# The start of a local-attention layer: two tiles projected together, the next layer's inputs shifted during the feed-forward, and the layer loop of two engines written out

## The chip, the core and the metric

One core of a Trainium2 chip runs the whole program in one launch. The metric is the device time of one execution in microseconds (us). The engines are TensorE (PE; its weight loads are PEld), VectorE (DVE), ScalarE (ACT), GpSimd (POOL) and SyncE (SP), each with its own in-order instruction stream; they order themselves by semaphores. PSUM has eight banks of 128 partitions x 512 floats.

## What is computed

The input is x (16 sequences x 256 tokens x 128 features, fp32). Four residual blocks follow one another, each closed by a layer norm: a linear attention, a two-layer local transformer, a causal attention with 16 heads, and a mixture of 8 experts. The change lies in the second, the local transformer. One of its two layers, cut to what matters:

```python
h = shift_token(x)              # features 64..127 are those of the token before
q, k, v = split(h @ wqkv, 3)    # 8 heads of 64
q = l2norm(q) * qs;  k = l2norm(k) * ksc
q, k = rotary_xpos(q, k)        # q*cos*scale + rotate_half(q)*sin*scale, likewise k
x = x + local_attention(q, k, v) @ wo        # windows of 64, looking back one window
h = (norm(shift_token(x)) * lg + lb) @ w1 + b1
a, g = split(h, 2)
x = x + (a * gelu(g)) @ w2 + b2
```

Layer 1 takes layer 0's x as its input.

## The kernel before

The local transformer is one block of code (`local_transformer`, L428 on). In it every engine but SP goes over the two layers with a hardware loop (`pe.Fori(0, LAYERS)` at L733, `pool.Fori` at L594, `act.Fori` at L861, `dve.Fori` at L1003). A sequence has 256 tokens, so two tiles of 128 tokens (`TILES = 2`), and 8 heads, so four head pairs. For a layer each engine calls `over_local` (L411): `start(layer)`, then `slot` for each sequence and head pair (8 slots written out, a hardware loop over six rounds of 8 slots at L418, 8 more written out), then `drain`. The feed-forward of the layer comes after it: a loop that normalises (L738) and a loop over 8 blocks of 512 tokens (L755 on PE, L882 on ACT, L1015 on DVE).

Per tile of a sequence the work ahead of the scores is a chain over four engines:

- POOL `shift` (L545, L548): copies x of a sequence into `h_fea[u]`, the second half of the features one token later. It needs x of layer l, written by the feed-forward of the layer before.
- PE `project` (L623): h times the q and k columns of wqkv, q into bank 0 and k into bank 1. It waits until `rotate_q` and `unit_k` have read the tile before out of these banks.
- ACT `square` (L780): squares of both banks, into the one buffer `sq`.
- DVE `sums` (L911, L913): sums of squares per head into `ss`.
- ACT `roots` (L786, L787): inverse norms into `root[j]`.
- DVE `unit_k` (L918): k times its inverse norm, from bank 1 into `k_unit`; DVE `rotate_q` (L921, L923): the two products of the rotation of q, from bank 0.
- POOL `rotate_k` (L553, L555, L556): the same for k, from `k_unit`.
- PE `turn_rotated` (L632): transposes q into bank 5 and k into bank 7; ACT `take_rotated` (L791) copies bank 5 out, DVE `take_rotated` (L928) bank 7.
- PE `values` (L639): v of both tiles through banks 5 and 7, copied by `take_values` (L795 on ACT, L932 on DVE).

In a layer's first slots this chain has no other work beside it. `start` of PE does tile 0 (project, turn), then tile 1 (project, turn), then the values, then it projects tile 0 of sequence 1. `start` of ACT and DVE does tile 0 to its end, tile 1 to its end, then the values, then the squares, sums and roots of sequence 1's tile 0. Slot 0 goes on with `rotate_q` of that tile on DVE ahead of `maxima(0)`, and `turn_rotated` of it on PE. The feed-forward uses banks 0 to 5 for its products and bank 6 for its result; PE issues the last product of a block (L763) once all three `hid` of it are there, so after banks 0 to 5 have been read. DVE writes the layer's x at L1022 (`ffn_written`). `rot`, the buffer of the rotated tiles, is the feed-forward's input `hn` too. At the end of a layer PE waits for the last L1022 (L765) and jumps back to L733; POOL waits for the same at the loop's head (L595) and then shifts.

Of the kernel before, what the change touches and what calls it, by code (L numbers as in the profile page):

```python
# [10 lines left out]
ALU = mybir.AluOpType  # L11
# [416 lines left out]
def local_transformer(nc, M, dram):  # L428

    ctx = ExitStack()  # L430
    with ctx:
# [77 lines left out]

        def exists(at, p, lag):  # L510
            return at is None or at * PAIRS + p >= lag
# [21 lines left out]
        def _(pool):  # L533
# [31 lines left out]
            def start(l):  # L565
                for s in range(2):
                    shift(l, s, s)
                pool.wait_ge(h_ready, C + 2 * l * SEQ + 4)
                for j in range(TILES):
                    rotate_k(l, 0, 0, j)  # L570
# [23 lines left out]
            with pool.Fori(0, LAYERS) as l:  # L594
                pool.wait_ge(ffn_written, C + l * NBLK)  # L595
                gate(pool, spare)
                over_local(pool, start, slot, drain, l)
# [11 lines left out]
        def _(pe):  # L609
# [7 lines left out]
            def project(l, s, u, j):  # L617
                if j == 0:
                    pe.wait_ge(h_ready, C + 2 * (l * SEQ + s) + 2)
                pe.wait_ge(q_rotated, C + tile(l, s, j))  # L620
                pe.wait_ge(k_unit_ready, C + tile(l, s, j))
                for part in range(2):
                    last = mm(bank(part), h_fea[u][:, j * P:(j + 1) * P], M.b_wqkv[:, l, part * INNER:(part + 1) * INNER], start=True, stop=True)  # L623
                last.then_inc(qk_made, 1)
# [59 lines left out]
            def start(l):  # L684
                five.at(l * FIVE_USES)
                two.at(l * TWO_USES)
                for j in range(TILES):
                    project(l, 0, 0, j)
                    turn_rotated(l, 0, j)
                values(l, 0, 0)  # L690
                project(l, 1, 1, 0)
# [41 lines left out]
            with pe.Fori(0, LAYERS) as l:  # L733
# [31 lines left out]
                pe.wait_ge(ffn_written, C + f0 + NBLK)  # L765
                gate(pe, spare)

        @block.scalar
        def _(act):
# [7 lines left out]
            def square(l, s, j):  # L777
                act.wait_ge(qk_made, C + tile(l, s, j) + 1)
                act.wait_ge(summed, C + tile(l, s, j))
                a(sq[:, :].rearrange("p (b n) -> p b n", b=2), M.psum[:, 0:2, :], ACT.Square).then_inc(squared, 1)  # L780
# [36 lines left out]
            def start(l):  # L817
                five.at(l * FIVE_USES)
                for j in range(TILES):
                    square(l, 0, j)  # L820
                    roots(l, 0, j)
                    take_rotated(0, j)
                take_values(0)
                square(l, 1, 0)
                roots(l, 1, 0)
# [63 lines left out]
        def _(dve):  # L889
# [25 lines left out]
            def unit_k(l, s, j):  # L915
                dve.wait_ge(rooted, C + tile(l, s, j) + 1)
                dve.wait_ge(k_rotated, C + tile(l, s, j))
                v.tensor_tensor(by_head(k_unit[:, :]), by_head(bank(1)), heads_wide(root[j][:, LO_H:], LO_D), ALU.mult).then_inc(k_unit_ready, 1)  # L918

            def rotate_q(l, s, j):  # L920
                v.tensor_tensor(by_head(rot_q[j][:, 0, :]), by_head(bank(0)), table(l, 0, j), ALU.mult)  # L921
                for t in range(2):
                    last = v.tensor_tensor(half_heads(rot_q[j][:, 1, :], t), half_heads(bank(0), 1 - t), table_half(l, 1, j, t), ALU.mult)  # L923
# [33 lines left out]
            def start(l):  # L957
                two.at(l * TWO_USES)
                for j in range(TILES):
                    sums(l, 0, j)  # L960
                    unit_k(l, 0, j)
                    rotate_q(l, 0, j)
                    take_rotated(0, j)
# [1483 lines left out]
```

## Time and profile before

| | |
|---|---|
| median of 3 runs | 2127.44 us (2125.37 to 2128.54) |
| the profiled execution | 2126.66 us, of which the trace spans 2124.8 us |
| PE busy | 1806.1 us (85% of the span) |
| DVE, ACT, POOL busy | 1300.6, 1113.9 and 978.7 us |
| mean granted clock of TensorE | 0.937 of full speed |

The local transformer lies at about 206 to 1232 us of the span: layer 0 from 212, its feed-forward from 628, layer 1 from 719, its feed-forward from 1140. The rows below give for each instruction its start in us from the span's start, its length and, in square brackets, how long its engine stood idle before it and what ended that. "x4" is a merged row of four instructions; its length is then busy time of all four.

### The profile page before, as it was taken

What the parts mean: (1) busy time and instruction counts of PE and PEld (TensorE: products, weight loads), DVE (VectorE), ACT (ScalarE), POOL (GpSimd) and SP (SyncE); (2) the same over time, 40 slices, a digit from 0 to 9 for tenths busy, and PEclk for the clock granted to TensorE, in tenths of its full rate; (3) what the DMA queues carried; (4) which work ended last, traced back from release to release, by engine and by line L of the source; (5) the groups of instructions that cost most, each with busy time, mean ns of one, the idle gap of its engine ahead of it and who ended that gap; (6) DMA issues with size and microseconds to landing.
All of it is one profiled execution on the core that took longest, in us unless ns stands there. A gap on an engine that the chain in (4) does not pass through costs nothing. (4 is left out here: it accounts for less than half of the span.)

```text
span 2124.8 us, 43098 instructions
## 1 busy us (share of the span) xinstructions
PE 1806.1 (85%) x11614; PEld 1227.0 (58%) x11615; DVE 1300.6 (61%) x3761; ACT 1113.9 (52%) x3629; POOL 978.7 (46%) x1371
## 2 busy tenths in 40 slices
PE   4665689999989779999998968999999999979990
PEld 2544355655553345556554436767667677758880
DVE  3777466666643356666663334777676667767675
ACT  3443366666653246666665225665565556634445
POOL 0000345454520044454543028687787777854342
PEclk9776799999999889999999969999999999989995
DMA  3001995000000000000000020000000000002213
GB/s 116 25 25 34 132 136 64 0 0 0 0 6 0 12 1 1 0 0 0 0 0 1 0 84 1 4 10 6 9 8 6 11 6 7 11 25 60 56 51 124
DMA packets 67469, 54.84 MB, mean 26 GB/s; under 512 B 6656, under 2 KB 61312, under 8 KB 66816
## 3 DMA queue, kind: packets, MB, share of 16 engines
q1 hardware_dynamic: 62976, 44.38, 11.8%
q0 software_dynamic: 4352, 8.95, 1.3%
q8 instruction: 42, 0.69, 0.1%
q14 instruction: 99, 0.81, 0.1%
HBM read 42.28 MB, written 28.48 MB: 33 GB/s over the span
## 5 line engine op out<-in xcount | busy, mean ns | idle before, releaser
L553 POOL TENSOR_TENSOR b_rot<-b_k_unit,b_tables 128x512 f32<-128x512 f32 x64 | 81.6, 1275 | 345.7 <-DVE b_k_unit L918 203.2
L632 PE MATMUL banks<-ident,b_rot 128*128 128x128 f32 x1024 | 147.6, 293 | 61.5 <-DVE b_rot L923 37.4
L808 ACT ACTIVATE b_prob<-banks,b_neg,b_q_scale 128x128 f32<-128x128 f32 x256 | 115.8, 452 | 118.9 <-DVE b_neg L954 118.9
L632 PEld LDWEIGHTS banks<-ident,b_rot 128*128 128x128 f32 x1024 | 118.2, 149 | 92.2 <-issue 55.5
L623 PE MATMUL banks<-b_wqkv,b_h 128*128 x256 | 127.2, 621 | 14.7 <-POOL b_h L548 8.0
L1673 DVE TENSOR_REDUCE c_neg<-banks 128x1 f32<-128x128 f32 x256 | 72.4, 283 | 105.0 <-PE banks L1404 88.6
L660 PE MATMUL banks<-ident,b_prob 128*128 128x128 f32 x768 | 112.3, 282 | 21.8 <-ACT b_v L795 20.8
L810 ACT ACTIVATE b_prob<-banks,b_neg,b_q_scale 128x192 f32<-128x192 f32 x256 | 128.8, 503 | 0.0
L952 DVE TENSOR_REDUCE b_mx<-banks 128x2 f32<-128x256 f32 x128 | 53.8, 421 | 118.2 <-PE banks L652 118.2
L1315 POOL TENSOR_SCALAR c_prob<-c_prob,c_inv_sum 128x128 f32<-128x128 f32 x128 | 77.1, 603 | 102.7 <-DVE c_inv_sum L1679 102.1
L1556 ACT ACTIVATE c_prob<-banks,c_neg 128x128 f32<-128x128 f32 x128 | 46.9, 366 | 146.0 <-DVE c_neg L1674 146.0
L1316 POOL TENSOR_SCALAR c_prob<-c_prob,c_inv_sum 128x256 f32<-128x256 f32 x128 | 118.2, 923 | 0.0
L1427 PE MATMUL banks<-c_prob_t,c_v 128*64 128x256 f32 (+1 forms) x1024 | 112.2, 340 | 3.2 <-issue 2.3
L2189 POOL DMA_INDIRECT expert_answers<-d_y,d_x_row x72 | 69.0, 958 | 99.1 <-ACT d_y L2006 96.8
L672 PE MATMUL banks<-b_prob_t,b_v 128*64 128x256 f32 (+1 forms) x1024 | 111.5, 339 | 2.2 <-ACT b_o_fea L815 2.2
L562 POOL TENSOR_TENSOR b_prob<-b_prob,b_inv_sum 128x256 f32<-128x256 f32 x128 | 78.5, 614 | 75.1 <-DVE b_inv_sum L944 68.4
L1684 DVE COPY c_prob_t<-banks 128x384 f32<-128x384 f32 x128 | 71.3, 557 | 67.5 <-PE banks L1414 61.3
L660 PEld LDWEIGHTS banks<-ident,b_prob 128*128 128x128 f32 x768 | 81.9, 141 | 52.7 <-ACT b_v L795 29.0
L1674 DVE TENSOR_REDUCE c_neg<-banks 128x1 f32<-128x256 f32 x256 | 106.3, 415 | 0.0
L563 POOL TENSOR_TENSOR b_prob<-b_prob,b_inv_sum 128x384 f32<-128x384 f32 x128 | 105.9, 827 | 0.0
L780 ACT ACTIVATE b_sq<-banks 128x1024 f32<-128x1024 f32 x64 | 65.5, 1023 | 67.6 <-PE banks L623 67.6
L928 DVE COPY b_k_fea<-banks 128x512 f32<-128x512 f32 x64 | 44.3, 692 | 88.9 <-PE banks L632 88.9
(354 smaller groups left out, 5365.3 us busy)
## 6 DMA issues: line engine op xcount, KB each, us to landing
expert_rows<-in_pad SPq DMA_DIRECT2D x8, 2064.0 KB, 43.2
d_x_row<-expert_rows SPq DMA_DIRECT2D x72, 64.5 KB, 1.8
d_w<-in_d_w SPq DMA_DIRECT2D x2, 2048.0 KB, 11.6
x_fea<-in_x_fea SPq DMA_DIRECT2D x16, 128.0 KB, 2.2
x_tok<-in_x SPq DMA_DIRECT2D x16, 128.0 KB, 2.2
out_x<-d_res SPq DMA_DIRECT2D x8, 256.0 KB, 2.3
b_wqkv<-in_b_wqkv SPq DMA_DIRECT2D x1, 1536.0 KB, 8.4
d_w<-in_c_w SPq DMA_DIRECT2D x1, 1536.0 KB, 11.2
```

What stands on the lines that cost most here:

```text
L553: nc.gpsimd.tensor_tensor(by_head(rot_k[j][:, 0, :]), by_head(k_unit[:, :]), table(l, 2, j), ALU.mult)
L562: nc.gpsimd.tensor_tensor(own[:, :, 0:P], own[:, :, 0:P], heads_wide(inv[:, :, 0], P), ALU.mult)
L563: nc.gpsimd.tensor_tensor(own[:, :, PW - S1:PW], own[:, :, PW - S1:PW], heads_wide(inv[:, :, 1], S1), ALU.mult).then_inc(normed, 1)
L623: last = mm(bank(part), h_fea[u][:, j * P:(j + 1) * P], M.b_wqkv[:, l, part * INNER:(part + 1) * INNER], start=True, stop=True)
L632: last = mm(bank(b)[:, c * P:(c + 1) * P], src[:, w, c * P:(c + 1) * P], M.ident[:, :], is_transpose=True, start=(w == 0), stop=(w == 1))
L660: last = nc.tensor.transpose(bank(b)[:, t * P:(t + 1) * P], prob[c % 4][:, k, t * P:(t + 1) * P], M.ident[:, :])
L672: last = mm(bank(6)[rows, j * P:TOK], v_tok[u][:, j, vc], prob_t[p % 2][k][:, j * TOK:j * P + TOK], start=(j == 0), stop=(j == TILES - 1))
L808: a(own_p[:, k, 0:P], bank(b)[:, 0:P], ACT.Exp, bias=own_n[:, k, 0:1], scale=q_scale[u][:, 0, 2 * p + k:2 * p + k + 1], accum_out=own_s[:, ...
L810: a(own_p[:, k, PW - S1:PW], bank(b)[:, P:P + S1], ACT.Exp, bias=own_n[:, k, 1:2], scale=q_scale[u][:, 1, 2 * p + k:2 * p + k + 1], accum_ ...
L1316: nc.gpsimd.tensor_scalar(own[:, P:PW], own[:, P:PW], inv_sum[p % 2][:, k, 1:2], None, ALU.mult).then_inc(S["normed"], 1)
L1427: last = mm(bank(OUT)[rows, j * P:TOK], v_tok[u][:, j, vc], prob_t[p % 2][k][:, j * TOK:j * P + TOK], start=(j == 0), stop=(j == TILES - 1))
L1674: v.tensor_reduce(neg[p % 2][k][:, 1:2], bank(b)[:, P:PW], AX, ALU.max, negate=True).then_inc(S["neg_ready"], 1)
```

## The change

- PE and POOL no longer loop over the layers in hardware; the two layers are written out. ACT and DVE keep their loops.
- PE projects both tiles of a layer's first sequence one behind the other, tile 0 into banks 0 and 1, tile 1 into banks 2 and 3 (`FIRST = (0, 2)`), before it transposes tile 0. It no longer waits for the end of the feed-forward before the projections, but behind them (`ffn_written` ahead of the first `turn_rotated`). It projects tile 0 of sequence 1 between the transposes of tile 0 and of tile 1, and no longer behind the values.
- ACT squares tile 1 ahead of taking tile 0's rotated q. DVE sums tile 1 ahead of taking tile 0's rotated k.
- POOL shifts the first two sequences of layer 1 as soon as block 0 of layer 0's feed-forward is written (512 tokens, those two sequences), and waits for the whole feed-forward only ahead of `rotate_k`.

```diff
@@ gpsimd
             def start(l):
+                if l > 0:
+                    pool.wait_ge(ffn_written, C + (l - 1) * NBLK + 1)
                 for s in range(2):
                     shift(l, s, s)
                 pool.wait_ge(h_ready, C + 2 * l * SEQ + 4)
+                pool.wait_ge(ffn_written, C + l * NBLK)
+                gate(pool, spare)
                 for j in range(TILES):
                     rotate_k(l, 0, 0, j)
...
-            with pool.Fori(0, LAYERS) as l:
-                pool.wait_ge(ffn_written, C + l * NBLK)
-                gate(pool, spare)
+            for l in range(LAYERS):
                 over_local(pool, start, slot, drain, l)
@@ tensor
-            def project(l, s, u, j):
+            def project(l, s, u, j, base=0, behind=0):
                 if j == 0:
                     pe.wait_ge(h_ready, C + 2 * (l * SEQ + s) + 2)
-                pe.wait_ge(q_rotated, C + tile(l, s, j))
-                pe.wait_ge(k_unit_ready, C + tile(l, s, j))
+                pe.wait_ge(q_rotated, C + tile(l, s, j) - behind)
+                pe.wait_ge(k_unit_ready, C + tile(l, s, j) - behind)
                 for part in range(2):
-                    last = mm(bank(part), ...
+                    last = mm(bank(base + part), ...
...
                 for j in range(TILES):
-                    project(l, 0, 0, j)
-                    turn_rotated(l, 0, j)
+                    project(l, 0, 0, j, FIRST[j], j)
+                pe.wait_ge(ffn_written, C + l * NBLK)
+                turn_rotated(l, 0, 0)
+                project(l, 1, 1, 0, 0, 1)
+                turn_rotated(l, 0, 1)
                 values(l, 0, 0)
-                project(l, 1, 1, 0)
...
-            with pe.Fori(0, LAYERS) as l:
+            for l in range(LAYERS):
                 over_local(pe, start, slot, drain, l)
...
-                pe.wait_ge(ffn_written, C + f0 + NBLK)
-                gate(pe, spare)
@@ scalar
-                for j in range(TILES):
-                    square(l, 0, j)
-                    roots(l, 0, j)
-                    take_rotated(0, j)
+                square(l, 0, 0)
+                roots(l, 0, 0)
+                square(l, 0, 1, FIRST[1])
+                take_rotated(0, 0)
+                roots(l, 0, 1)
+                take_rotated(0, 1)
@@ vector
-                for j in range(TILES):
-                    sums(l, 0, j)
-                    unit_k(l, 0, j)
-                    rotate_q(l, 0, j)
-                    take_rotated(0, j)
+                sums(l, 0, 0)
+                unit_k(l, 0, 0)
+                rotate_q(l, 0, 0)
+                sums(l, 0, 1)
+                take_rotated(0, 0)
+                unit_k(l, 0, 1, FIRST[1])
+                rotate_q(l, 0, 1, FIRST[1])
+                take_rotated(0, 1)
```

## Rows read from the trace of the kernel before

**Rows 1.** The page, part 1: busy time of each engine.
```profile
PE 1806.1 (85%) x11614; PEld 1227.0 (58%) x11615; DVE 1300.6 (61%) x3761; ACT 1113.9 (52%) x3629; POOL 978.7 (46%) x1371
```
**Rows 2.** Stretches: start:end, length, busy us of each engine, granted clock, DMA share, GB/s.
```profile
722.00:723.00 1.00, 0.00 (x0) 0.00 (x0) 0.00 (x0) 0.00 (x0) 0.47 (x2) 0.98 0.90 308
...
740.00:741.00 1.00, 1.00 (x3) 0.19 (x1) 0.00 (x0) 0.00 (x0) 0.00 (x0) 0.98 0.00 0
...
780.00:1100.00 320.00, 294.16 (x1970) 188.20 (x1970) 209.13 (x479) 204.94 (x657) 159.56 (x242) 1.00 0.00 0
```
**Rows 3.** Timeline: end of layer 0's feed-forward, first projection of layer 1.
```profile
716.14 2.92 PE L763 MATMUL banks<-b_hid,b_w 128*128 128x512 f32 x6
...
719.13 1.28 ACT L862 ACT_TABLE_LOAD   x1 [2.03 <-issue]
719.22 0.75 DVE L1022 SCALAR_TENSOR_TENSOR xb<-banks,b_cols,xb 128x512 f32 x1 [1.34 <-PE banks L763]
...
720.40 0.39 POOL L545 COPY b_h<-xb 64x256 f32 x1 [99.27 <-DVE xb L1022]
...
725.77 3.77 PE L623 MATMUL banks<-b_wqkv,b_h 128*128 x4 [6.71 <-issue]
...
729.66 1.02 ACT L780 ACTIVATE b_sq<-banks 128x1024 f32<-128x1024 f32 x1 [9.25 <-PE banks L623]
730.72 1.22 DVE L911 TENSOR_REDUCE b_ss<-b_sq 128x16 f32<-128x1024 f32 x1 [10.75 <-ACT b_sq L780]
```
**Rows 4.** Lines L733, L1003, L418: sequencer instructions, ns min/median/max, first to last start.
```profile
L733 PEldq COMPARE_BRANCH  x1: 5031/5031/5031, 720.3 to 720.3; - x1
...
L1003 DVEq COMPARE_BRANCH  x1: 56/56/56, 719.5 to 719.5; - x1
L1003 DVEq FUSED_REGOPS  x1: 88/88/88, 722.4 to 722.4; - x1
...
L418 PEldq COMPARE_BRANCH  x6: 76/208/227, 338.1 to 578.4; - x6
```
**Rows 5.** Timeline: layer 1 from its first unit_k to the first slots.
```profile
732.84 0.69 DVE L918 TENSOR_TENSOR b_k_unit<-banks,b_root 128x512 f32<-128x512 f32 x1 [0.69 <-ACT b_root L787]
...
734.93 3.73 PE L632 MATMUL banks<-ident,b_rot 128*128 128x128 f32 x16 [5.38 <-DVE b_rot L923]
...
736.37 0.19 POOL L556 COPY b_q_scale<-b_root 128x8 f32<-128x8 f32 x1
...
736.93 0.60 ACT L791 ACTIVATE b_q_fea<-banks 128x512 f32<-128x512 f32 x1 [4.21 <-PE banks L632]
...
738.46 2.67 PE L623 MATMUL banks<-b_wqkv,b_h 128*128 x4
738.70 0.69 DVE L928 COPY b_k_fea<-banks 128x512 f32<-128x512 f32 x1 [3.91 <-PE banks L632]
...
749.77 2.13 PE L639 MATMUL banks<-b_wqkv,b_h 128*128 x4
...
753.74 1.02 ACT L780 ACTIVATE b_sq<-banks 128x1024 f32<-128x1024 f32 x1 [2.06 <-PE banks L623]
...
754.79 1.22 DVE L911 TENSOR_REDUCE b_ss<-b_sq 128x16 f32<-128x1024 f32 x1 [2.16 <-ACT b_sq L780]
...
759.00 3.67 PE L632 MATMUL banks<-ident,b_rot 128*128 128x128 f32 x16 [4.35 <-DVE b_rot L923]
```
**Rows 6.** Timeline: the same places at the start of layer 0.
```profile
213.94 3.77 PE L623 MATMUL banks<-b_wqkv,b_h 128*128 x4 [8.01 <-POOL b_h L548]
...
218.89 1.22 DVE L911 TENSOR_REDUCE b_ss<-b_sq 128x16 f32<-128x1024 f32 x1 [6.92 <-ACT b_sq L780]
...
242.86 1.22 DVE L911 TENSOR_REDUCE b_ss<-b_sq 128x16 f32<-128x1024 f32 x1 [2.16 <-ACT b_sq L780]
```
**Rows 7.** Timeline of PE: projection and transposes of a tile at the full clock.
```profile
261.21 1.09 PE L632 MATMUL banks<-ident,b_rot 128*128 128x128 f32 x8 [0.49 <-DVE b_prob_t L936]
262.14 1.88 PE L623 MATMUL banks<-b_wqkv,b_h 128*128 x4
```

More of the change, by code:

```diff
@@ L508, in two_before @@
             return l * TWO_USES + (3 if at == 0 else 8 if at == 1 else 8 * s - 1)
+        FIRST = (0, 2)
         def exists(at, p, lag):
@@ L615, in _ @@
             turned = [[None, None], [None, None]]
-            def project(l, s, u, j):
+            def project(l, s, u, j, base=0, behind=0):
                 if j == 0:
                     pe.wait_ge(h_ready, C + 2 * (l * SEQ + s) + 2)
-                pe.wait_ge(q_rotated, C + tile(l, s, j))
-                pe.wait_ge(k_unit_ready, C + tile(l, s, j))
+                pe.wait_ge(q_rotated, C + tile(l, s, j) - behind)
+                pe.wait_ge(k_unit_ready, C + tile(l, s, j) - behind)
                 for part in range(2):
-                    last = mm(bank(part), h_fea[u][:, j * P:(j + 1) * P], M.b_wqkv[:, l, part * INNER:(part + 1) * INNER], start=True, stop=True)
+                    last = mm(bank(base + part), h_fea[u][:, j * P:(j + 1) * P], M.b_wqkv[:, l, part * INNER:(part + 1) * INNER], start=True, stop=True)
                 last.then_inc(qk_made, 1)
@@ L775, in _, with square @@
             act.wait_ge(tables_ready, READY)
-            def square(l, s, j):
+            def square(l, s, j, base=0):
                 act.wait_ge(qk_made, C + tile(l, s, j) + 1)
                 act.wait_ge(summed, C + tile(l, s, j))
-                a(sq[:, :].rearrange("p (b n) -> p b n", b=2), M.psum[:, 0:2, :], ACT.Square).then_inc(squared, 1)
+                a(sq[:, :].rearrange("p (b n) -> p b n", b=2), M.psum[:, base:base + 2, :], ACT.Square).then_inc(squared, 1)
             def roots(l, s, j):
@@ L913, in sums, with unit_k, rotate_q @@
                 v.tensor_scalar(ss[:, :], ss[:, :], 1e-24, None, ALU.max).then_inc(summed, 1)
-            def unit_k(l, s, j):
+            def unit_k(l, s, j, base=0):
                 dve.wait_ge(rooted, C + tile(l, s, j) + 1)
                 dve.wait_ge(k_rotated, C + tile(l, s, j))
-                v.tensor_tensor(by_head(k_unit[:, :]), by_head(bank(1)), heads_wide(root[j][:, LO_H:], LO_D), ALU.mult).then_inc(k_unit_ready, 1)
-            def rotate_q(l, s, j):
-                v.tensor_tensor(by_head(rot_q[j][:, 0, :]), by_head(bank(0)), table(l, 0, j), ALU.mult)
+                v.tensor_tensor(by_head(k_unit[:, :]), by_head(bank(base + 1)), heads_wide(root[j][:, LO_H:], LO_D), ALU.mult).then_inc(k_unit_ready, 1)
+            def rotate_q(l, s, j, base=0):
+                v.tensor_tensor(by_head(rot_q[j][:, 0, :]), by_head(bank(base)), table(l, 0, j), ALU.mult)
                 for t in range(2):
-                    last = v.tensor_tensor(half_heads(rot_q[j][:, 1, :], t), half_heads(bank(0), 1 - t), table_half(l, 1, j, t), ALU.mult)
+                    last = v.tensor_tensor(half_heads(rot_q[j][:, 1, :], t), half_heads(bank(base), 1 - t), table_half(l, 1, j, t), ALU.mult)
                 last.then_inc(q_rotated, 1)
```

## The prediction

> **What bounds the kernel now.** I read the page's busy times first. PE is busy 85% of the span and no other engine over 61% [rows 1]; in the middle of a layer PE is at 294 of 320 us and its granted clock is full [rows 2]. The change leaves that stretch as it is. Next I read the timeline where a layer begins, because all the diff's edits lie there. Layer 1's start is one chain over all engines: PE's last feed-forward product begins at 716.14, the first projection not before 725.77, and the sums of tile 0 at 730.72 [rows 3]. From there each step waits for the one before (PE stood 5.38 us before tile 0's transposes), down to the sums of sequence 1's tile 0 at 754.79, on which the first maxima and the next transposes at 759.00 hang [rows 5]. Nothing else ends these waits, and every engine's stream passes through them, so what this chain loses the program loses. Layer 0's start is the same chain: sums at 218.89, sums of the next sequence at 242.86 [rows 6]. Last I read the branch rows, for why PE starts at 725.77: the x it waits for was done at 719.97 (719.22 + 0.75), POOL's first shift of two copies was through by 721.44, but the branch back to the loop's head took 5.031 us from 720.3 [rows 3, 4].
>
> **Part 1: layer 1's projections come earlier.** The shifts leave the chain. PE no longer waits for L1022 nor jumps back, and its next waits (shift done, q and k of the last tile read) have long been met. In the loop, products L763 that begin at t are followed by the next block's after 2.76 us (an estimate from the six at 0.43 us steps and their 2.92 us of busy time). So the projection of tile 0 begins at 716.14 + 2.76 = 718.9. The clock is still full there, and a projection takes 1.88 us at it [rows 7], not 3.77 as at the half clock [rows 3]: done at 720.8, tile 1's at 722.5. ACT's table load ends at 720.41, so it hides and the square begins at 720.9 (before: 725.77 + 3.77 + 0.12) and ends at 721.95. DVE could sum at 721.95, but it keeps its loop: its branch is at 719.5 and its first register instruction behind it at 722.4 [rows 4]. That is next late in place of PE; the sums begin at 722.5. Gain over 730.72: **8.2 us**. Without the cover of DVE's jump it would be 8.8; if DVE's jump took as long as PE's did (719.5 + 5.0), it would be 6.2.
>
> **Part 2: tile 1 begins before tile 0 is through (both layers).** Call the start of tile 0's sums S. Unchanged offsets, from the rows of layer 1 (S = 730.72) [rows 3, 5]: unit_k S+2.1, tile 0's transposes of q S+4.2, its rotate_k done S+5.85, ACT takes q until S+6.8, PE's next projection S+7.7, DVE takes k from S+8.0 to S+8.7. What is new:
> - Square 1 follows roots 0 on ACT and ends by about S+3.1; its projection is done by then (in layer 0 at the latest 3.77 us after the first, at S+2.6). Sums 1 follows rotate_q 0 on DVE at S+4.1 and takes 1.4 us with its second instruction. Both lie in waits of their engines, cost nothing, and are done at S+5.5, before ACT is free at S+6.8.
> - Roots 1 (two of 0.22 us) end at S+7.3. So unit_k 1 waits only for DVE's taking of k 0: S+8.6. Rotate_q 1 follows and ends 2.0 us after unit_k's start, as for tile 0 (732.84 to 734.8): S+10.6. Rotate_k 1 ends 3.72 us after unit_k's start (732.84 to 736.56) [rows 5]: S+12.35.
> - Sequence 1's projection sits on PE between the transposes, from S+7.7 for about 2.6 us [rows 5]: until S+10.3, before q 1 is there at S+10.6. It costs nothing; if rotate_q 1 came 0.5 us earlier it would begin to.
> - Q 1 is transposed at S+10.7 and k 1 at S+12.5. The clock rises about 9.3 us after S (740.0 - 730.7 [rows 2]), as PE is busy in the same way until then, so these take 1.09 us each [rows 7], and the values begin at S+13.4. Before it was 749.77, S+19.05: **5.65 us** sooner.
> - Before, the square of sequence 1's tile 0 began 3.97 us after the values (753.74 - 749.77), as its projection stood behind them [rows 5]. Now the projection is long done and ACT's taking of v 0 is ahead of it: v 0's product ends 1.0 us after the values' start, the copy takes 0.6, so it begins at +1.75; **2.2 us** sooner. DVE's copy of v 1 ends at S+16.2 and the square at S+16.1, so the sums begin at S+16.2 instead of S+24.0 (242.86 - 218.89 = 23.97; 754.79 - 730.72 = 24.07) [rows 5, 6].
>
> Part 2 gives 23.97 - 16.2 = 7.8 us in layer 0 and 24.07 - 16.2 = 7.85 in layer 1. From these sums on, slot 0 has its old distances.
>
> **Moved or added at no cost.** POOL's four shifts of 0.39 us now run near 665, where POOL idles (99.27 us before 720.40 [rows 3]); no engine waits for them there, and if they held DVE up one for one, it would be 1.6 us once. POOL's new wait for the feed-forward is met at 720.0, before its first rotate_k (S+3.1); behind it stand only the rotations. PE's new wait for it, ahead of the first transposes, is met before 722.5; behind it everything of PE is queued, but q 0 comes only at S+4.2. SP's queue is untouched. Registers that held the layer become constants; an estimate of 0 to 1 us either way. Sums 1 runs beside rotate_k 0, which no row shows; if it held POOL up for its whole 1.22 us, each layer's k 0, and so unit_k 1, would come 1.2 us later: 2.4 us in all. I take 0, because its end has slack of 1.3 us and DVE's and POOL's work overlaps elsewhere in the chain without longer rows.
>
> **The sum**, against the profiled execution: 2126.66 - 8.2 - 7.8 - 7.85 = 2102.8. The median lies 0.8 above that execution, so 2127.44 - 23.85 = **2103.6**.
>
> **A rule against it.** PE's inner loop of 8 slots turns back in 0.21 us [rows 4], though by the counts of the long stretch a turn of 48 us holds about 296 matmuls and as many weight loads [rows 2]. The Trainium skill's "Runtime: NRT & Kernel Launch", section "Instruction fetch mechanics", says that an instruction is there without delay only in the current two-page window (256 instructions a page) and that a taken branch out of it waits for a fetch. By its letter these turns would each stall; the trace disagrees, at 0.21 us. It agrees for L733, at 5.03 us.
>
> **Rivals.**
> 1. *PE's wait for code stays.* The branch cost may be the price of reaching code that PE has not run lately, and layer 1's written-out code is new. Then 5.0 us come behind the loop's end at 718.1: first projection at 723.1 + 0.5, at the half clock since it fell at 722.96 [rows 2], square at 727.5, sums at 728.55. Part 1 gives 2.2 instead of 8.2: 2109.6. For it: 5.03 us once paid. Against it: the fall out of the inner loop of 8 slots takes 0.076 us [rows 4]. Chance 12%.
> 2. *The clock stays up in gaps that I have cold.* PE stands 4.2 us before tile 0's transposes (722.5 to 726.7) and 4.0 before the next sequence's; the clock fell 3.9 us after PE's end at 719.06. Full clock would give about 0.9 on tile 0's transposes (3.73 for 16 against 2 x 1.09, the first half hidden by rotate_k) and up to 1.6 on the next: 5 us over two layers, 2098.6. Against it: both gaps are over 3.9 us. Chance 12%.
> 3. *Only part of it comes through.* If unit_k 1 or the first slots wait for something that doesn't move, part 2 shrinks; were it lost altogether, 2127.4 - 8.2 = 2119.2. Chance 5%.
> 4. *The change does not do what it says*: DVE's jump hides PE's gain and the two-tile order only reorders waits; within 4.2 us of before, 2125. Chance 3%.
> 5. *Slower: the inner loop's turns begin to stall.* Place: PE's branch at L418, 5 taken turns a layer. Price: 5.03 instead of 0.21 us, 4.8 a turn, if the written-out code lies so that a turn's first instructions are gone when it ends. From 5 such turns of 10 it outweighs the gain; all 10 give 2103.6 + 48.2 = 2151.8. Against it: a turn's length doesn't change. Chance 4%.
>
> **The numbers.** The forecast has 64%, its own range is 2100.5 to 2107 (2.4 and 1.6 us of unknown holds above, the register estimate and a little clock below). To reach 8 in 10 the range takes in rivals 1 and 2: **2098.5 to 2110.5**. About 0.2% (4.2 us) is what a measurement of this kernel can tell from no change: faster 93%, same 3%, slower 4%.
>
> **What would show it.** In the changed kernel's timeline: L623 right behind L763 at 718.9 less layer 0's gain (711.1), eight matmul rows without idle time and no long branch on PE; L911 of layer 1 about 11.4 us behind that; a second L911 4.1 us behind the first; values 13.4 and the third L911 16.2 us behind S in both layers. The layer's middle should keep 48 us a turn. A PE gap of 5 us before L623 shows rival 1, transposes of 1.09 us right behind S+4.2 rival 2. The prediction is wrong if S does not move ahead of the jumps, or if the distance from the first to the third sums stays near 24 us.

## The result and the profile after

| | before | after |
|---|---|---|
| median | 2127.99 us (2125.37 to 2130.75, 4 runs) | 2102.77 us (2101.67 to 2103.85, 4 runs) |
| profiled execution, and its span | 2126.66, 2124.8 | 2102.61, 2100.5 |
| mean granted clock | 0.937 | 0.941 |

The ratio is 0.9881, interval 0.9864 to 0.9898: 25.2 us faster (21.7 to 28.9 by the interval), where 23.85 were forecast; the time, 2102.77 us, is 0.8 under the forecast 2103.6. The page's first row of after, beside [rows 1]:

```profile
PE 1800.0 (86%) x11614; PEld 1223.8 (58%) x11615; DVE 1299.0 (62%) x3761; ACT 1115.3 (53%) x3629; POOL 977.9 (47%) x1371
```

The counts of instructions are the same. PE is busy 6 us less. In the two stretches where the layers start it does the same instructions (58 and 65) in 15.5 and 16.6 us instead of 18.3 and 21.3, at a mean granted clock of 0.83 and 0.92 instead of 0.69 and 0.74. The rest of the gain is waiting that has gone. In after's code L627 is a tile's projection (L623 before), L636 the transposes of a rotated tile (L632), L643 the values (L639), L769 the last feed-forward product (L763), L784 the square (L780), L917 the sums (L911), L924 unit_k (L918). After's timeline where layer 1 begins answers to [rows 3, 5]; columns as there (start, length, engine, line, what, idle time before):

```profile
707.29 2.92 PE L769 MATMUL banks<-b_hid,b_w 128*128 128x512 f32 x6
...
710.05 3.60 PE L627 MATMUL banks<-b_wqkv,b_h 128*128 128x512 f32 x8
...
710.38 0.75 DVE L1031 SCALAR_TENSOR_TENSOR xb<-banks,b_cols,xb 128x512 f32 x1 [1.34 <-PE banks L769]
...
712.05 1.02 ACT L784 ACTIVATE b_sq<-banks 128x1024 f32<-128x1024 f32 x1 [0.45 <-PE banks L627]
...
713.63 1.22 DVE L917 TENSOR_REDUCE b_ss<-b_sq 128x16 f32<-128x1024 f32 x1 [2.50 <-ACT b_sq L784]
...
717.86 1.21 DVE L917 TENSOR_REDUCE b_ss<-b_sq 128x16 f32<-128x1024 f32 x1
...
718.04 3.35 PE L636 MATMUL banks<-ident,b_rot 128*128 128x128 f32 x16 [4.39 <-issue]
...
721.23 1.88 PE L627 MATMUL banks<-b_wqkv,b_h 128*128 128x512 f32 x4
...
722.04 0.68 DVE L924 TENSOR_TENSOR b_k_unit<-banks,b_root 128x512 f32<-128x512 f32 x1
...
724.03 1.09 PE L636 MATMUL banks<-ident,b_rot 128*128 128x128 f32 x8 [0.92 <-DVE b_rot L929]
...
725.71 1.09 PE L636 MATMUL banks<-ident,b_rot 128*128 128x128 f32 x8 [0.59 <-POOL b_q_scale L558]
...
726.64 2.07 PE L643 MATMUL banks<-b_wqkv,b_h 128*128 128x512 f32 x4
...
728.20 1.02 ACT L784 ACTIVATE b_sq<-banks 128x1024 f32<-128x1024 f32 x1
...
729.36 1.21 DVE L917 TENSOR_REDUCE b_ss<-b_sq 128x16 f32<-128x1024 f32 x1
...
733.48 1.09 PE L636 MATMUL banks<-ident,b_rot 128*128 128x128 f32 x8 [3.74 <-DVE b_rot L929]
```

Both projections stand right behind the last product, as one row of eight with no idle time ahead of it. The first sums S follow that product by 713.63 - 707.29 = 6.34 us (before 14.58). The second sums are 4.2 us behind S, the values 13.0, the third sums 15.73. Layer 0's start, beside [rows 6], gives 15.77:

```profile
212.74 5.18 PE L627 MATMUL banks<-b_wqkv,b_h 128*128 128x512 f32 x8 [7.27 <-POOL b_h L550]
...
217.38 1.22 DVE L917 TENSOR_REDUCE b_ss<-b_sq 128x16 f32<-128x1024 f32 x1 [5.90 <-ACT b_sq L784]
...
221.56 1.07 PE L636 MATMUL banks<-ident,b_rot 128*128 128x128 f32 x8 [3.64 <-issue]
...
233.15 1.21 DVE L917 TENSOR_REDUCE b_ss<-b_sq 128x16 f32<-128x1024 f32 x1
```

The distances in time between fixed places of the program say where the rest lies. They stand here for all kernels, since the experiments are judged by them: y is the start of the last L769 (L763) product, S0 and S1 are the first sums of layers 0 and 1, T0 and T1 the third, "local layers" the two stretches from T to the feed-forward's first product and "rest" all from the start of layer 1's last feed-forward write on. Us, each from one profiled execution:

| kernel | S0 | S0 to T0 | local layer 0 | y to projection | y to S1 | S1 to T1 | local layer 1 | rest | span |
|---|---|---|---|---|---|---|---|---|---|
| before | 218.89 | 23.97 | 385.70 | 9.63 | 14.58 | 24.07 | 385.76 | 893.61 | 2124.8 |
| after | 217.38 | 15.77 | 385.86 | 2.76 | 6.34 | 15.73 | 385.22 | 895.24 | 2100.5 |
| e1 | 218.14 | 24.43 | 385.65 | 2.76 | 6.36 | 23.19 | 385.27 | 899.42 | 2120.4 |
| e2 | 219.77 | 16.09 | 386.17 | 9.61 | 14.56 | 16.00 | 386.49 | 894.92 | 2113.0 |
| e3 | 218.28 | 15.52 | 385.29 | 5.10 | 8.26 | 15.77 | 386.99 | 895.50 | 2103.6 |
| e4 | 218.79 | 18.65 | 385.27 | 2.76 | 6.50 | 19.19 | 385.19 | 893.40 | 2105.1 |
| e5 | 220.50 | 24.01 | 385.74 | 8.15 | 13.10 | 22.79 | 385.36 | 895.21 | 2125.0 |
| e6 | 219.36 | 15.50 | 386.28 | 6.13 | 10.00 | 15.81 | 384.97 | 891.96 | 2103.4 |
| e7 | 219.97 | 13.58 | 386.30 | 2.76 | 6.56 | 13.72 | 386.21 | 896.43 | 2102.7 |
| e8 | 218.74 | 15.41 | 382.73 | 2.76 | 5.73 | 15.59 | 382.17 | 909.62 | 2107.8 |
| e9 | 223.71 | 15.78 | 385.34 | 2.76 | 6.75 | 15.63 | 385.18 | 912.50 | 2123.1 |
| e10 | 219.70 | 14.72 | 382.63 | 2.76 | 5.74 | 15.56 | 382.25 | 895.48 | 2093.7 |
| e11 | 219.35 | 14.22 | 384.07 | 2.76 | 5.73 | 13.88 | 383.34 | 892.25 | 2092.5 |
| a1 (after again) | 218.38 | 15.55 | 386.58 | 2.76 | 6.29 | 15.96 | 385.35 | 898.51 | 2105.6 |

Three terms carry the gain: 8.20 us in layer 0's start, 8.24 from y to S1, 8.34 in layer 1's start, 24.8 together; the spans differ by 24.3. Outside the three, stages that no edit touches move by several us from run to run (rest: 892 to 900 but for e8 and e9), so a median is a coarser judge here than a distance. S0 is such a place too: it lies between 217.4 and 220.5 in all kernels but e9.

### The profile page after: what moved, and what is told of

It reads as the page before. It is cut to its first block and busy times, and to the rows that moved or that the text cites. A ratio compares the mean times of both kernels' runs of the same rounds, so it can differ in the third digit from the quotient of the medians.

```text
span 2100.5 us, 42789 instructions
## 1 busy us (share of the span) xinstructions
PE 1800.0 (86%) x11614; PEld 1223.8 (58%) x11615; DVE 1299.0 (62%) x3761; ACT 1115.3 (53%) x3629; POOL 977.9 (47%) x1371
## 5 line engine op out<-in xcount | busy, mean ns | idle before, releaser
L636 PE MATMUL banks<-ident,b_rot 128*128 128x128 f32 x1024 | 141.8, 286 | 51.5 <-DVE b_prob_t L942 24.8
L636 PEld LDWEIGHTS banks<-ident,b_rot 128*128 128x128 f32 x1024 | 113.8, 145 | 79.6 <-DVE b_prob_t L942 29.2
L627 PE MATMUL banks<-b_wqkv,b_h 128*128 128x512 f32 x256 | 123.9, 609 | 7.3 <-POOL b_h L550 7.3
L564 POOL TENSOR_TENSOR b_prob<-b_prob,b_inv_sum 128x256 f32<-128x256 f32 x128 | 78.6, 614 | 75.8 <-DVE b_inv_sum L950 69.2
L1693 DVE COPY c_prob_t<-banks 128x384 f32<-128x384 f32 x128 | 71.3, 557 | 68.4 <-PE banks L1423 62.3
L803 ACT ACTIVATE b_prob_t<-banks 128x384 f32<-128x384 f32 x128 | 62.9, 491 | 65.7 <-PE banks L664 65.4
L175 POOL TENSOR_TENSOR x_tok<-x_tok,a_bo 128x256 f32<-128x256 f32 x16 | 11.4, 723 | 183.7 <-DMA x_tok<-in_x 183.5
## 6 DMA issues: line engine op xcount, KB each, us to landing
d_w<-in_d_w SPq DMA_DIRECT2D x2, 2048.0 KB, 10.7
```

Source lines behind the costliest of these rows:

```text
L564: nc.gpsimd.tensor_tensor(own[:, :, 0:P], own[:, :, 0:P], heads_wide(inv[:, :, 0], P), ALU.mult)
L627: last = mm(bank(base + part), h_fea[u][:, j * P:(j + 1) * P], M.b_wqkv[:, l, part * INNER:(part + 1) * INNER], start=True, stop=True)
L636: last = mm(bank(b)[:, c * P:(c + 1) * P], src[:, w, c * P:(c + 1) * P], M.ident[:, :], is_transpose=True, start=(w == 0), stop=(w == 1))
```

## Experiments

Ratios are to the kernel before on the same chip, with 95% intervals.

**Each part alone.** e1 is after with before's order of work in the start, on PE (below), ACT and DVE:

```diff
-                for j in range(TILES):
-                    project(l, 0, 0, j, FIRST[j], j)
+                project(l, 0, 0, 0)
...
-                project(l, 1, 1, 0, 0, 1)
+                project(l, 0, 0, 1)
...
+                project(l, 1, 1, 0)
...
```

> Layers written out on PE and POOL and layer 1's first shifts during the feed-forward, but the start's old order on PE, ACT and DVE (tile 0 to its end, then tile 1, one pair of banks). Theory (two separate gains): the distance from the feed-forward's last product (L763 of the kernel before) to layer 1's first sums shrinks by 8.2 us, to 6.3, and the distance from the first to the third sums stays near 24 us in both layers. Time: about 16.5 us over the changed kernel, 2119.3 us. Rival (the written-out code brings little, the two-tile order all of it): 2125 or more. Rival (the two gains overlap, each alone brings most): under 2112.

e2 is after with the hardware loops over the layers (PE's below, and POOL's) and the old place of the shifts, but the new order within the start:

```diff
-                if l > 0:
-                    pool.wait_ge(ffn_written, C + (l - 1) * NBLK + 1)
...
-            for l in range(LAYERS):
+            with pe.Fori(0, LAYERS) as l:
...
+                pe.wait_ge(ffn_written, C + f0 + NBLK)
+                gate(pe, spare)
```

> The two-tile order of a start on all four engines, but PE and POOL with their hardware loops over the layers, PE waiting for the whole feed-forward before its jump, and POOL shifting only then. Theory: the distance from the first to the third sums is 15.8 us in both layers as in the changed kernel, the 5.0 us branch of PE is back, layer 1's first sums are 14.6 us behind the feed-forward's last product as before. Time: about 16.5 us under the kernel before, 2111.5 us. Rival (the two gains overlap): nearer to the changed kernel, 2105. Rival (the order brings little): over 2120.

Measured: e1 2118.48 us (8 runs), ratio 0.9948 [0.9929, 0.9966]; e2 2115.85 us (6 runs), 0.9936 [0.9915, 0.9957]. In e1 y to S1 falls to 6.36, while the distances to T stay near 24 (24.43 and 23.19); in e2 these fall to 16.09 and 16.00, while y to S1 stays at 14.56. So by the distances the two parts are independent, and their terms add up to the whole. The medians lie 10.2 and 12.8 us under before's 2128.65, 23.0 together. e2's is 4.4 us above what was expected of it; its interval, 9.2 to 18.1 us of gain, holds the 16.0 that its distances gained, but it is too wide to confirm them. In e2 PE's sequencer still shows the long jump (ns min/median/max of one, first to last start):

```profile
L736 PEldq COMPARE_BRANCH  x1: 5011/5011/5011, 713.7 to 713.7; - x1
```

**The shifts' early place.** e3 keeps all but the place of the shifts:

```diff
-                if l > 0:
-                    pool.wait_ge(ffn_written, C + (l - 1) * NBLK + 1)
+                pool.wait_ge(ffn_written, C + l * NBLK)
+                gate(pool, spare)
```

> The changed kernel, but POOL waits for the whole feed-forward before layer 1's first two shifts; the layers stay written out. Theory: PE's first projection of layer 1 waits for POOL's first two copies, which end about 1.2 us after the last write of the feed-forward (0.75 us long, starting with the release by PE), so the projection begins about 2.6 us later, the square too, and the sums about 2.1 us later since VectorE's jump hid 0.5 of it: 2104.9 us. Rival (the early shift carries the gain, the written-out code none): 5 us or more over the changed kernel. Rival (VectorE's jump hides it all): no difference.

Measured: 2107.71 us (6 runs), 0.9900 [0.9878, 0.9922]. Timeline of e3, where layer 1 begins:

```profile
710.61 0.39 POOL L547 COPY b_h<-xb 64x256 f32<-64x256 f32 x1 [98.92 <-DVE xb L1029]
...
711.61 3.70 PE L625 MATMUL banks<-b_wqkv,b_h 128*128 128x512 f32 x8 [2.18 <-POOL b_h L550]
...
714.77 1.22 DVE L915 TENSOR_REDUCE b_ss<-b_sq 128x16 f32<-128x1024 f32 x1 [4.42 <-ACT b_sq L782]
```

y to S1 is 8.26 instead of 6.34: the early shifts are worth 1.9 us once. The projection starts 2.3 us later, and DVE's jump hides the difference. The median alone would not tell e3 from after: their intervals overlap. The early shifts cost nothing where they now stand. In after they run beside the feed-forward, and the DVE work beside them keeps its 0.75 us:

```profile
655.94 0.39 POOL L547 COPY b_h<-xb 64x256 f32<-64x256 f32 x1 [44.33 <-DVE xb L1031]
...
657.39 0.75 DVE L1028 SCALAR_TENSOR_TENSOR b_hid<-banks,b_cols,b_lnv 128x512 f32<-128x512 f32 x1 [1.64 <-ACT b_lnv L892]
```

**The projection in the middle.** e4 puts the next sequence's projection back behind the values:

```diff
-                project(l, 1, 1, 0, 0, 1)
...
+                project(l, 1, 1, 0)
```

> The changed kernel, but sequence 1's first tile is projected behind the values again, not between the transposes of tile 0 and of tile 1. Theory: ScalarE's square of it waits for PE again, 3.97 us behind the values' start instead of 1.55; both layers lose 2.2 to 2.4 us, so 4.6 us in all: 2107.4 us; the values may come up to 0.4 us sooner since PE is free between the transposes. Rival (that projection held up tile 1's transposes, so putting it last gives back as much): within 1 us of the changed kernel.

Measured: 2107.50 us (6 runs), 0.9906 [0.9886, 0.9927]; S to T 18.65 and 19.19, that is 2.9 and 3.5 us more than in after. PE's timeline of e4 in layer 0, and then the stretch 228 to 229 of e4 and of after (start:end, length, busy us of PE, weight loads, DVE, ACT, POOL, granted clock, two figures of DMA traffic in the form of [rows 2]):

```profile
222.97 3.65 PE L636 MATMUL banks<-ident,b_rot 128*128 128x128 f32 x16 [3.12 <-issue]
229.26 3.38 PE L636 MATMUL banks<-ident,b_rot 128*128 128x128 f32 x16 [2.64 <-DVE b_rot L929]
232.47 2.07 PE L643 MATMUL banks<-b_wqkv,b_h 128*128 128x512 f32 x4
```

```profile
228.00:229.00 1.00, 0.00 (x0) 0.00 (x0) 1.00 (x3) 0.00 (x0) 0.87 (x1) 0.50 1.20 102
```

```profile
228.00:229.00 1.00, 0.90 (x8) 0.66 (x7) 0.00 (x0) 0.06 (x1) 1.00 (x2) 1.00 1.14 132
```

I had expected the values sooner and 2.2 to 2.4 us of loss behind them. The values came not sooner but at S+13.69 and S+14.23 (after 13.05, 13.01). Without the projection PE stands 2.64 us in the gap, the granted clock is 0.50, and tile 1's 16 transposes take 3.38 us; in after they are 1.09 + 1.09 at full clock. In layer 0 tile 1's transposes begin at the same distance from S in both (10.47 in e4, 10.43 in after). So the projection in the gap does two things. It spares the queue behind the values (2.2 of the 2.9 us in layer 0), and it brings PE's clock back for the transposes that follow: the clock is 0.50 in both kernels when tile 0's transposes end, and in after it rises while the projection runs (0.50 from 225 to 226, 0.99 from 226 to 227). That gives the other 0.6 us in layer 0. In layer 1 the values come 1.2 us later, of which 0.6 lie ahead of the transposes (they begin at S+11.04 against 10.40).

**What the jump costs.** e5 is before, with the feed-forward's weights of the next layer asked for later, so that no transfer of theirs runs beside PE's jump:

```diff
                 sp.wait_ge(ffn_written, C + l * NBLK)
+                sp.wait_ge(two_read, C + l * TWO_USES + 16)
                 sp.dma_start(w1[:, :], dram["b_w1"][l, :, :]).then_inc(ffn_loaded, 16)
```

> The kernel before, but SyncE loads a layer's feed-forward weights only after the layer's second sequence has been under way, some 40 us after the layer's start, so no transfer runs while PE branches back to the head of its layer loop. Theory A (the branch costs 5.0 us because PE's code comes behind the weights, which the DMA engines carry from 721.0 to 723.3 at 0.8 to 0.9 of their time, while VectorE's and ScalarE's jumps of 2.9 and 2.4 us begin ahead of them): the branch takes about 3 us, layer 1's first sums come 2 us sooner. Theory B (PE's jump costs 5 us by itself): 5.0 us as before. Time 2126 or 2128 us; one look can't tell these by the time, the branch's own length does.

e6 is after, but PE keeps its loop over layers (with no wait at its end):

```diff
-            for l in range(LAYERS):
+            with pe.Fori(0, LAYERS) as l:
```

> The changed kernel, but with PE's hardware loop over the layers (POOL's stays written out); PE doesn't wait for the feed-forward's last write before it branches back, so the branch starts 0.2 us behind the release of the last product's weights instead of 1.1 us later. Theory A (above): the branch takes about 3 us and ends before the weights' transfer is under way, the first projection begins 5.9 us behind the last product's start instead of 2.76, and the sums 9.5 us behind it instead of 6.3: 2106 us. Theory B: the branch takes 5.0 us, the projection runs at the half clock, sums 12.5 us behind: 2109 us.

Measured: e5 2126.82 us in one run; e6 2104.46 us (4 runs), 0.9881 [0.9864, 0.9897]. The sequencer's rows of e5 and e6, and e6's timeline behind its jump:

```profile
L734 PEldq COMPARE_BRANCH  x1: 3551/3551/3551, 721.9 to 721.9; - x1
```

```profile
L739 PEldq COMPARE_BRANCH  x1: 3531/3531/3531, 712.1 to 712.1; - x1
```

```profile
716.15 5.39 PE L627 MATMUL banks<-b_wqkv,b_h 128*128 x8 [3.21 <-issue]
...
720.01 1.22 DVE L917 TENSOR_REDUCE b_ss<-b_sq 128x16 f32<-128x1024 f32 x1 [6.17 <-ACT b_sq L784]
```

The jump took 5.03 and 5.01 us where the weights' transfer began with it, and 3.55 and 3.53 where it didn't (in e5 it came later; in e6 it was issued 1.8 us into the jump), each in one execution. So 1.5 us of the 5.0 come with the transfer beside it, and 3.5 are the jump's own; theory A had expected about 3. In e6 the jump still delays the projection by 3.37 us (6.13 against 2.76), and with the clock that falls in the gap S1 comes 3.66 us later (10.00 against 6.34). So the 6.87 us by which the projection comes nearer to y (9.63 to 2.76) have three parts: 3.37 for the jump, 1.48 for the transfer beside it (9.63 - 8.15, e5), and 2.02 for the wait for the feed-forward's last write ahead of the jump (8.15 - 6.13, e6). The medians don't show this (2104.46 against 2102.77 and 2105.80): it is as large as their spread, and the distances do.

**An order that shortens the chain further.** e7 does unit_k and rotate_q of both tiles ahead of taking tile 0:

```diff
                 square(l, 0, 0)
                 roots(l, 0, 0)
                 square(l, 0, 1, FIRST[1])
+                roots(l, 0, 1)
                 take_rotated(0, 0)
-                roots(l, 0, 1)
                 take_rotated(0, 1)
...
                 sums(l, 0, 1)
-                take_rotated(0, 0)
                 unit_k(l, 0, 1, FIRST[1])
                 rotate_q(l, 0, 1, FIRST[1])
+                take_rotated(0, 0)
                 take_rotated(0, 1)
```

> The changed kernel with one more reordering: ScalarE does tile 1's roots ahead of taking tile 0's q, VectorE does unit_k and rotate_q of tile 1 ahead of taking tile 0's k. Theory (in the changed kernel tile 1 waits only for VectorE's place in line behind the copy of k 0): unit_k 1 comes 5.9 us behind the first sums, when POOL is done with k 0, instead of 8.4; rotate_k 1 ends at 9.6 instead of 12.1; PE becomes the bound (k 0, projection, q 1, k 1 one behind the other), the values begin at 11.5 instead of 13.0, the third sums at 14.2 instead of 15.75: 1.5 us a layer, 2099.7 us. Rival (the copy of k 0, now behind rotate_q 1, holds up the transposes of k 1 or the clock falls): no gain.

Measured: 2105.54 us (4 runs), 0.9887 [0.9871, 0.9904]; after had 0.9881, and run again (a1) 0.9892. S to T is 13.58 and 13.72, 2.2 and 2.0 us less than after. So the start is shorter by more than expected, and the time shows nothing of it. The clock in the slots behind the start could be the reason. Stretch 250 to 255 us, after, e7 and a1 (columns as above):

```profile
250.00:255.00 5.00, 4.08 (x23) 2.56 (x23) 2.61 (x7) 2.55 (x10) 3.80 (x8) 1.00 1.24 130
```

```profile
250.00:255.00 5.00, 5.00 (x19) 3.63 (x18) 1.67 (x5) 2.46 (x9) 2.93 (x6) 0.56 1.30 117
```

```profile
250.00:255.00 5.00, 5.00 (x18) 3.92 (x19) 2.23 (x6) 2.46 (x9) 2.92 (x6) 0.50 1.25 130
```

After is at full clock there and e7 at 0.56, but a1, which is after itself, is at 0.50. So this fall does not tell the two orders apart. The distances say that most of the gain lasts to the end of the local layers: S0 to T0 and local layer 0 together are 399.9 us in e7, against 401.6 in after and 402.1 in a1, in layer 1 399.9 against 401.0 and 401.3. Behind them 2.2 us go again: layer 1's feed-forward, from its first product to the last block's, takes 63.3 us in e7 and 62.3 in after, and "rest" is 1.2 us longer. S0 came 2.6 us later in that execution. That these losses come from the new order is not shown.

**All engines written out.** ACT and DVE keep their loops over layers in after. e8 writes them out too:

```diff
-            with act.Fori(0, LAYERS) as l:
+            for l in range(LAYERS):
...
-            with dve.Fori(0, LAYERS) as l:
+            for l in range(LAYERS):
```

> The changed kernel, ScalarE's and VectorE's layer loops written out too. Theory: VectorE's jump (2.9 us from its branch to its next instruction) is the last to be late at layer 1's start; without it the sums begin with the end of the square, 5.8 us behind the feed-forward's last product instead of 6.34: 0.5 us, 2102.2 us, not to be told from the changed kernel by the time. Rival (VectorE's jump costs more than that, the square ends earlier too as ScalarE's table load comes 2 us sooner): 1 to 2 us.

Measured: 2113.36 us (4 runs), 0.9933 [0.9915, 0.9950]: slower than after by 8 to 11 us (2105.80 and 2102.77), although y to S1 fell to 5.73 and each local layer to 382.7 and 382.2, 3.1 us less than after. The loss is in "rest", 909.6 against 895.2, in the causal stage, whose source no edit touches. Its loop's branches on DVE (six turns, first to last start), after and e8:

```profile
L1043 DVEq COMPARE_BRANCH  x6: 55/63/74, 1390.6 to 1780.6; - x6
```

```profile
L1043 DVEq COMPARE_BRANCH  x6: 55/63/74, 1377.6 to 1786.4; - x6
```

A turn takes 390.0 / 5 = 78.0 us in after and 408.8 / 5 = 81.8 in e8. In all other kernels of the table but e9 it takes 77.7 to 78.6 us. The five turns cost e8 18.8 us, more than the 14.4 of "rest": the stretch from the last feed-forward write to the first branch is 5.9 us shorter than in after, as it is in e6 (5.6), which has quick turns. The edit puts 214 more instructions ahead of this loop in DVE's stream and 228 in ACT's; in the loop itself it changes nothing. The next experiment moves DVE's code alone: after, with 86 idle semaphore increments on DVE ahead of layer 0.

```diff
             last.then_inc(tables_ready, 1)
+            for _ in range(86):
+                gate(dve, spare)
             dve.wait_ge(table_loaded, 16)
```

> The changed kernel with 86 semaphore increments on VectorE where it waits for the rotary scales' transfer (2.1 us of idle time ahead of layer 0); nothing else. They move all of VectorE's later code by 86 instructions, which with the 128 of the written-out layer make up the 214 by which the kernel with all four layer loops written out moved it. Theory (where VectorE's code lies relative to its instruction fetches sets what a turn of the causal attention's loop costs; that kernel lost some 18 us there, with stalls of 1.6 to 1.8 us on VectorE just behind the loop's head): the causal loop's turns take 82 us instead of 78, the kernel 2118 to 2122 us. Rival (those 18 us came from ScalarE's or other code, or from loops that lost their registers): within 2 us of the changed kernel.

So e9 has DVE's code 86 instructions behind its place in after, and e8 214; the two differ by 128. e10 is e8 with 42 such increments on DVE and 28 on ACT, which makes the shift against after 256 on both; e11 is e10 with e7's order; a1 is after once more, on the same chip.

> All four engines' layer loops written out, with 42 idle semaphore increments on VectorE and 28 on ScalarE, where both wait ahead of layer 0, so that the code of the later stages moves by 256 instructions on both instead of 214 and 228. Theory (as above): the causal loop's turns are back at 78 us, and the gains that this kernel showed in the layers stay, 3 us in each (from the third sums to the start of the feed-forward 382.5 us instead of 385.5) and 0.6 us at layer 1's start: 2096 us. Rival (placement isn't it): 2113 us as without the increments.

> The last kernel with the further reordering (ScalarE's roots 1 ahead of taking q 0, VectorE's unit_k 1 and rotate_q 1 ahead of taking k 0). Theory: another 2.1 us in each layer from the first to the third sums (13.6 us instead of 15.7): 2092 us, the fastest of all. Rival: the two gains don't add, 2096 us.

> The changed kernel itself, so that the experiments have it on their own chip: 0.988 of the kernel before, as in its first runs; distances at both layers' starts within 0.3 us of the first trace (6.3, 15.8, 15.7 us). The start of the first feed-forward, 63.2 us from its first product to the last block's in the first trace and 62.3 in all but two others, shows whether that 0.9 us belongs to the change or to the run.

Measured against before (2127.97 us in 15 runs): e9 2125.74 us (10 runs), 0.9989 [0.9978, 1.0000]; e10 2092.89 us (4 runs), 0.9833 [0.9815, 0.9851]; e11 2094.34 us (5 runs), 0.9847 [0.9828, 0.9865]; a1 2105.80 us (4 runs), 0.9892 [0.9871, 0.9912]. The loop's branches on DVE in e9 and in e10:

```profile
L1045 DVEq COMPARE_BRANCH  x6: 55/63/74, 1394.3 to 1802.2; - x6
```

```profile
L1047 DVEq COMPARE_BRANCH  x6: 55/63/72, 1384.3 to 1773.2; - x6
```

Turns of 81.6 and 77.8 us. The shift on DVE alone brings the slow turns back, and a shift by 256 doesn't. DVE's first work behind the loop's head, in after, in e9 and in e10, shows a part of the loss:

```profile
1471.75 0.29 DVE L1682 TENSOR_REDUCE c_neg<-banks 128x1 f32<-128x128 f32 x1 [3.38 <-issue]
```

```profile
1481.86 0.29 DVE L1684 TENSOR_REDUCE c_neg<-banks 128x1 f32<-128x128 f32 x1 [5.76 <-issue]
```

```profile
1465.38 0.29 DVE L1686 TENSOR_REDUCE c_neg<-banks 128x1 f32<-128x128 f32 x1 [3.04 <-issue]
```

"issue" is time in which DVE waited for nothing that the profile shows: 5.76 us in e9, 3.38 and 3.04 in the others (3.01 in before). So in the quick kernels too DVE stands about 3 us behind the jump back of each turn, and a slow turn has a second such gap, right behind the head. In e8 it comes a few instructions later:

```profile
1461.72 0.29 DVE L1682 TENSOR_REDUCE c_neg<-banks 128x1 f32<-128x128 f32 x1 [3.18 <-issue]
1461.93 0.41 DVE L1683 TENSOR_REDUCE c_neg<-banks 128x1 f32<-128x256 f32 x1
1463.97 0.29 DVE L1682 TENSOR_REDUCE c_neg<-banks 128x1 f32<-128x128 f32 x1 [1.63 <-ACT c_prob L1566]
```

The 1.63 us stand under the name of an ACT instruction; in after the same instruction follows with no idle time. So where DVE's code lies sets the turn. That the boundaries of fetched blocks do it is argued, from four positions (0 and 256 quick, 86 and 214 slow), and as 86 and 214 lie 128 apart, these four can't tell blocks of 128 instructions from blocks of 256. The Trainium skill's "Runtime: NRT & Kernel Launch", section "Instruction fetch mechanics", says that code is fetched in pages of 256 instructions, and that most engines hold 512. By it (an estimate) the loop's 399 instructions on DVE lie within two pages at some positions and in three at others; the four turns fit this only if the loop begins 28 to 41 instructions behind a boundary in after, and where it begins was not determined. The 3 us behind the head of the quick kernels do not fit it, as by the rule the head would still be held there. PE's and POOL's later code moved from before to after, with their layers written out, and the turn stayed (77.9 and 78.0 us).

e9's loss has a second part. The 86 increments stand ahead of layer 0 (e9, then e10 with 42):

```profile
215.95 0.43 DVE L908 TENSOR_TENSOR b_tables<-rotary,b_table_scale 128x256 f32<-128x256 f32 x1 [7.39 <-issue]
```

```profile
211.96 0.43 DVE L910 TENSOR_TENSOR b_tables<-rotary,b_table_scale 128x256 f32<-128x256 f32 x1 [3.32 <-issue]
```

In after DVE stood 1.71 us ahead of this instruction, for the transfer that brings its operand; the 86 increments made it 7.39, and the wait went into S0: 223.71 against 217.38. They follow one another from 207.5 to 215.8, about 0.1 us each, and the wait that was there before hides a part of them (with e10's 42 the gap is 3.32):

```profile
L78 DVEq EVENT_SEMAPHORE  x86: 21/21/21, 207.5 to 215.8; - x86
```

e10 is the quickest kernel of the study, 35.1 us under before and 12.9 under after on the same chip; of that, some 7 us are its own by the distances: 3 us a layer in the local layers (a turn of the slots' loop L418 takes 47.6 to 47.7 us instead of 47.97; that this comes from the registers that ACT and DVE no longer keep for the layer is not shown) and 0.6 at S1. The rest of the 12.9 lies in stages that no edit touches. A version without e10's idle increments, its code shifted in another way, was not tried. In e11 e7's order again shortens the starts (0.5 and 1.7 us against e10) and again brings nothing: its local layers are 1.4 and 1.1 us longer (384.07 and 383.34 against 382.63 and 382.25), and its ratio lies within e10's interval.

a1's distances are within 0.3 us of after's, as expected (6.29, 15.55, 15.96). Layer 0's feed-forward, from its first product to the last block's, takes 63.4 us in it and 63.2 in after, against 62.3 in before, and 62.3 too in e1 to e5 and e8 to e10. So the 0.9 us came back with the kernel; it is not in the forecast's sum, and its cause stays open.

## Why the prediction was right

- **Part 1, 8.2 us:** measured 14.58 - 6.34 = 8.24, and 8.22 in e1 alone. Its steps: projection at y+2.76 (forecast 2.76), full clock (8 rows in 3.60 us), the table load hidden, the square 4.76 behind y (forecast 4.76). DVE's jump is what is late next: the square ends at 713.07 and the sums start at 713.63, 0.56 later (forecast 0.55). e8, with that jump gone, gains 0.61.
- **Part 2, 7.8 and 7.85 us:** measured 8.20 and 8.34. The forecast was a little too long at each step of tile 1: unit_k 1 in layer 1 began at S+8.41 (forecast 8.6), the q transposes at S+10.40 (10.7), the values at S+13.05 and 13.01 (13.4), the third sums at S+15.75 (16.2). The middle projection I had priced at "nothing" and 2.2 us of order; e4 shows that it also brings the clock back, without which the values would have come 0.6 us later. My sum had the full clock from before's row (9.3 us behind S), where PE had a projection at that place too; that this projection carried the term I had not seen, and that the new order kept one there was luck. In after the clock rose about 8.6 us behind S in layer 0 and 7.3 in layer 1.
- **Moved or added at no cost:** the shifts cost nothing (e3 and the 0.75 us row), POOL's and PE's new waits nothing. Sums 1 beside rotate_k 0 did not hold POOL up: its last step of rotate_k 0 ended at 719.63, S+6.0 (forecast S+5.85). S0 came 1.5 us earlier than before, outside the sum, but only 0.5 earlier in a1, and later than before in e2, e6 and e7, whose work up to S0 is as in after: it varies from run to run.
- **Rival 1** (PE waits for new code): no. The row at 710.05 has no idle time ahead of it. By e5 and e6 the 5.03 us were 3.5 for the jump and 1.5 for the transfer beside it; the written-out code pays neither here.
- **Rival 2** (clock stays up in gaps): half. Tile 0's first 8 transposes took 1.07 us in layer 0, and the next sequence's 1.09 in layer 1; the other of the two was at the half clock for 8 transposes or more in each layer. PE had stood 3.64 us ahead of tile 0's transposes in layer 0 and 4.39 in layer 1. In layer 0 this gained nothing, as tile 0's k transposes waited for POOL and ran at the half clock (8 in 1.97 us). The 1.4 us by which the gain passed the forecast lie within its interval.
- **Rivals 3 and 4:** no, both parts came whole.
- **Rival 5** (turns of the local loop stall) did not happen in after:

```profile
L418 PEldq COMPARE_BRANCH  x12: 76/208/225, 328.9 to 1064.3; - x12
```

  A turn took 47.97 us (before 48.05). But its mechanism is real, on another engine and in another stage: e8 and e9 pay 3.6 to 3.8 us a turn in the causal loop. After escaped it, with turns of 78.0 us as before, because ACT and DVE keep their loops and so their later code stays where it was; the prediction did not have this reason, and so far it was luck. In weighing the page's rule against PE I had read its window as the same for all engines; the Trainium skill's "Runtime: NRT & Kernel Launch", section "Instruction fetch mechanics", gives PE room for 2048 instructions, so by it a turn of some 670 can stay there, and the 0.21 us of [rows 4] agree.

## What to carry to other kernels

Where a stage begins, all engines pass one chain; follow it hand to hand, and fill each engine's gap with a step whose inputs have long been there (a second tile, the next sequence's projection). Such a step pays twice if it also brings the matmul engine's clock back. Judge a further reordering by the distance to the end of the layer and by the whole time, with a repeat of the old kernel beside it, and not by the start that it shortens: e7's start was 2 us shorter in each layer, and its time was the same. When code is written out, look at the turns of every later loop on every engine, not only of the one edited: where its instructions lie can cost more than the loop that was removed.

## What the runs showed of the hardware

- A jump back over a whole layer cost PE 3.5 us, and 5.0 with a weight transfer beside it (e2, e5, e6); one over some 670 instructions 0.21 us.
- DVE stood 3.0 to 3.4 us behind the jump back of a loop of 399 instructions, in the quick kernels too (before, after, e10).
- The turn of a loop whose source is untouched went from 78.0 to 81.8 us when 214 instructions were added ahead of it on DVE, to 81.6 with 86, and to 77.8 with 256 (e8, e9, e10).
- 86 idle semaphore increments on DVE took about 0.1 us each and lengthened the gap that they stand in by 5.7 us (7.39 - 1.71, e9).
